# The order of partial sums, loads and last additions in a quantised graph layer with layer norms

## The diff under test

`sums` takes one half at a time and counts how many are left for its group, so the additions of a group can come in any order and each group has a semaphore of its own. The second half of own x is loaded ahead of the scan pieces and own adj behind all of them. The orders of the calls on TensorE, ScalarE and VectorE are new, with 28 `keep_awake` matmuls (they write into a bank that is not read, on constants) ahead of the first products in place of 30, and 16 behind them in place of 3. Tile 7 is normalised by ScalarE. The third group's last addition goes to GpSimd, and SyncE reads the flag ahead of the last store. The long lists of calls are cut below.

```diff
@@ -56,7 +56,7 @@
 HALF = P // 2
 
 
-BY_POOL = (0, 1, 2, 3, 7, 8, 9, 10)
+BY_POOL = (0, 1, 2, 3, 8, 9, 10)
 BY_ACT = tuple(i for i in range(TILES) if i not in BY_POOL)
...
@@ -86,8 +86,8 @@
 
         @block.sync
         def _(sp):
-            sync_fast(sp)
-            with sp.If(needed(sp)):
+            general_is_needed = sync_fast(sp, needed)
+            with sp.If(general_is_needed):
                 sync_general(sp)
...
-    summed, x1_ready, o_bn_written, o_stats = sem("summed"), sem("x1_ready"), sem("o_bn"), sem("o_stats")
+    summed = [sem(f"summed{g}") for g in range(G)]
+    x1_ready, o_bn_written, o_stats = sem("x1_ready"), sem("o_bn"), sem("o_stats")
...
@@ -272,15 +273,21 @@
         load_weight(0)
         load_weight(1)
         load_x(0)
+        load_x(1)
         load_scan(0)
         load_scan(1)
-        load_x(1)
-        load_adj()
         load_scan(2)
         load_scan(3)
-        for g in range(G):
+        load_adj()
+        def store(g):
             sp.wait_ge(res_ready[g], 1)
             sp.dma_start(out[g * P:(g + 1) * P, :], res[:, g, :]).then_inc(stored, 16)
+
+        for g in range(G - 1):
+            store(g)
+        general_is_needed = needed(sp)
+        store(G - 1)
+        return general_is_needed
...
+        left = [2 * TILES] * G
+
+        def sums(i, g, part):
             pe.wait_ge(support_ready, i + 1)
-            pe.wait_ge(lo_ready, i + 1)
-            for part in (hi, lo):
-                mm = pe.matmul(psum[:, g, :], part[:, i, g * P:(g + 1) * P], support[:, i, :],
-                               start=(i == 0 and part is hi), stop=(i == TILES - 1 and part is lo))
-            if i == TILES - 1:
-                mm.then_inc(summed, 1)
+            pe.wait_ge(hi_ready if part is hi else lo_ready, i + 1)
+            left[g] -= 1
+            mm = pe.matmul(psum[:, g, :], part[:, i, g * P:(g + 1) * P], support[:, i, :],
+                           start=(left[g] == 2 * TILES - 1), stop=(left[g] == 0))
+            if left[g] == 0:
+                mm.then_inc(summed[g], 1)
...
         w_sum_all()
-        keep_awake(pe, 16)
+        keep_awake(pe, 14)
         transposes(0)
-        keep_awake(pe, 4)
+        keep_awake(pe, 3)
         transposes(1)
+        keep_awake(pe, 3)
+        products(0)
+        transposes(2)
+        products(1)
         keep_awake(pe, 2)
-        products(0)
-        products(1)
-        keep_awake(pe, 3)
         bases(0)
-        transposes(2)
-        indices(0)
-        sums(0, 1)
         transposes(3)
         products(2)
-        sums(0, 0)
-        sums(1, 1)
-        sums(1, 0)
-        sums(0, 2)
-        sums(0, 3)
         products(3)
-        sums(1, 2)
-        sums(1, 3)
+        keep_awake(pe, 3)
+        indices(0)
+        keep_awake(pe, 7)
         bases(1)
-        sums(2, 0)
-        sums(2, 1)
-        sums(2, 2)
-        sums(3, 0)
-        sums(3, 1)
-        sums(3, 2)
-        sums(2, 3)
+        keep_awake(pe, 4)
+        sums(0, 0, hi)
+        sums(0, 1, hi)
+        sums(0, 2, hi)
+        sums(0, 3, hi)
+        sums(1, 0, hi)
+        sums(1, 1, hi)
+        sums(1, 2, hi)
+        sums(2, 0, hi)
+        sums(2, 1, hi)
         indices(1)
-        sums(3, 3)
+        sums(0, 2, lo)
+        sums(0, 1, lo)
+        sums(3, 0, hi)
+        sums(0, 0, lo)
...
+        sums(10, 2, lo)
+        sums(7, 2, hi)
+        sums(10, 2, hi)
+        sums(9, 2, lo)
+        sums(7, 2, lo)
+        sums(7, 3, hi)
+        sums(9, 3, hi)
+        sums(6, 3, hi)
+        sums(10, 3, hi)
+        sums(7, 3, lo)
+        sums(4, 3, lo)
+        sums(9, 3, lo)
+        sums(6, 3, lo)
+        sums(8, 3, lo)
+        sums(10, 3, lo)
+        sums(5, 3, lo)
+        sums(8, 3, hi)
...
@@ -479,49 +535,50 @@
         deviations(0)
         scale_weight(1)
         scale_weight(2)
-        sweep(0)
         scale_weight(3)
         copy_transposed(0)
+        deviations(1)
+        sweep(0)
+        copy_transposed(1)
         sweep(1)
-        copy_transposed(1)
         scale_products(0)
-        deviations(1)
+        copy_transposed(2)
         scale_products(1)
+        copy_transposed(3)
+        sweep(2)
+        sweep(3)
+        scale_products(2)
+        scale_products(3)
         upper_halves(0)
         upper_halves(1)
         upper_halves(2)
         upper_halves(3)
-        copy_transposed(2)
-        sweep(2)
-        copy_transposed(3)
-        sweep(3)
-        scale_products(2)
-        scale_products(3)
         upper_halves(4)
...
-            dve.wait_ge(summed, g + 1)
+            dve.wait_ge(summed[g], 1)
...
@@ -740,97 +797,96 @@
         statistics(1)
         aggregate(1)
         w_coefficients()
+        coefficients(0)
         scale_first_weight()
-        coefficients(0)
-        last_sweep = sweep(0)
-        last_sweep = sweep(1)
         statistics(2)
         aggregate(2)
-        counted_at = count_found(0, last_sweep)
         statistics(3)
         aggregate(3)
+        last_sweep = sweep(0)
+        coefficients(1)
+        last_sweep = sweep(1)
+        counted_at = count_found(0, last_sweep)
         bound_support(0)
         placed = place_found(0, counted_at)
-        coefficients(1)
+        bound_support(1)
         lanes_of(0, placed)
-        lower_halves(0)
-        bound_support(1)
-        lower_halves(1)
         last_sweep = sweep(2)
         index_of_found()
-        lower_halves(2)
-        maximum(1)
-        lower_halves(3)
         last_sweep = sweep(3)
-        maximum(2)
-        maximum(3)
         counted_at = count_found(1, last_sweep)
         bound_support(2)
         placed = place_found(1, counted_at)
         bound_support(3)
         lanes_of(1, placed)
+        lower_halves(0)
         statistics(4)
         aggregate(4)
-        lower_halves(4)
+        totalled = index_of_late()
+        maximum(1)
         coefficients(2)
-        totalled = index_of_late()
         statistics(5)
         aggregate(5)
-        lower_halves(5)
+        maximum(2)
+        lower_halves(1)
...
         over_one(totalled)
-        bound_support(9)
-        bound_support(10)
-        need_of_general()
         row_sum(0)
         row_statistics(0)
         row_aggregate(0)
         row_shift(0)
         row_sum(1)
+        need_of_general()
         row_statistics(1)
         row_aggregate(1)
         row_shift(1)
         row_sum(2)
         row_statistics(2)
         row_aggregate(2)
+        row_shift(2)
         row_sum(3)
-        row_shift(2)
         row_statistics(3)
         row_aggregate(3)
         row_above(3)
-        row_result(2)
         row_result(3)
...
@@ -914,10 +970,10 @@
             pool.tensor_scalar(wq[:, c, :], w_int[:, c, :], WGT_LEVELS, -WGT_LEVELS, ALU.min,
                                ALU.max).then_inc(wq_ready[c], 1)
 
+        normalise(0)
         clip(0)
-        normalise(0)
+        normalise(1)
         clip(1)
-        normalise(1)
         clip(2)
         clip(3)
         normalise(2)
@@ -929,12 +985,12 @@
         gather(4)
         gather(5)
         gather(6)
-        normalise(7)
         normalise(8)
         normalise(9)
         normalise(10)
         row_result(0)
         row_result(1)
+        row_result(2)
```

More of the change, by code:

```diff
@@ L254, in next_lower_halves, with sync_fast @@
                                  op1=ALU.subtract).then_inc(lo_ready, 1)
-    def sync_fast(sp):
+    def sync_fast(sp, needed):
         def load_scan(c):
@@ L310, in products @@
             mm.then_inc(product_ready, 1)
-        def sums(i, g):
+        left = [2 * TILES] * G
+        def sums(i, g, part):
             pe.wait_ge(support_ready, i + 1)
-            pe.wait_ge(lo_ready, i + 1)
-            for part in (hi, lo):
-                mm = pe.matmul(psum[:, g, :], part[:, i, g * P:(g + 1) * P], support[:, i, :],
-                               start=(i == 0 and part is hi), stop=(i == TILES - 1 and part is lo))
-            if i == TILES - 1:
-                mm.then_inc(summed, 1)
+            pe.wait_ge(hi_ready if part is hi else lo_ready, i + 1)
[4 more added lines that the diff above has]
+                mm.then_inc(summed[g], 1)
         def bases(n):
@@ L379, in tensor_fast @@
+        sums(0, 3, hi)
[4 more added lines that the diff above has]
+        sums(2, 1, hi)
+        indices(1)
+        sums(0, 2, lo)
+        sums(0, 1, lo)
+        sums(3, 0, hi)
+        sums(0, 0, lo)
+        sums(3, 1, hi)
+        sums(2, 2, hi)
+        sums(3, 2, hi)
+        sums(2, 3, hi)
+        sums(1, 3, hi)
+        sums(3, 3, hi)
+        sums(0, 3, lo)
         transposes(4)
+        sums(1, 0, lo)
+        sums(1, 1, lo)
+        sums(1, 2, lo)
@@ L380, in tensor_fast @@
+        sums(1, 3, lo)
         products(4)
         transposes(5)
-        sums(4, 0)
-        sums(4, 1)
-        sums(4, 2)
-        transposes(6)
-        products(5)
-        sums(4, 3)
+        sums(2, 0, lo)
+        sums(2, 1, lo)
+        sums(3, 0, lo)
+        sums(3, 1, lo)
```

(109 more changed lines are left out.)

## The program it belongs to

```python
h = jnp.maximum(_layernorm(x), 0.0)
# quantised layer: 4-bit activations, 3-bit-level weights
support = jnp.matmul(quantised(h), quantised(weight)); support = quantised(relu(support))
x = x + jnp.matmul(adj / s, support_q) * s * support_delta      # adj: 4096 x 4096, about 0.05% off the diagonal
h = jnp.maximum(_layernorm(x), 0.0)
x = x + L1(h)     # L1 is attention over listed pairs, masked by an aggregator matrix, self score 1e-07
```

## The kernel as it stood

| what | value |
|---|---|
| time, median of 3 runs (lowest, highest) | 80.15 us (79.98, 80.49) |
| the profiled execution: its own time | 79.93 us |
| its span, slowest core (all cores) | 77.0 us (74.4 to 77.0) |
| PE busy, weight loads apart | 49.3 us (64%) |
| DVE busy | 53.0 us (69%) |
| ACT busy | 36.7 us (48%) |
| POOL busy | 28.4 us (37%) |
| chain that ended last | PE 34%, DVE 27%, DMA 13%, POOL 7% |

### Profiler output for the unedited kernel

The page is one execution under the profiler, slowest core; times in us unless marked ns, Lnnn a source line. Parts: engine busy times, 40 slices in busy tenths (PEclk is TensorE's granted clock), DMA queues, the critical chain, the costliest instruction groups (busy, mean ns, idle before and its releaser), DMA issues.

```text
span 77.0 us, 965 instructions; the slowest of 8 cores (74.4 to 77.0 us)
## 1 busy us (share of the span) xinstructions
PE 49.3 (64%) x245; PEld 23.6 (31%) x245; DVE 53.0 (69%) x150; ACT 36.7 (48%) x80; POOL 28.4 (37%) x50
## 2 busy tenths in 40 slices
PE   0800049639990099999992759998968999960000
PEld 0400037235340065344331223543524344420000
DVE  0006459998719999921999989668999357799800
ACT  5100001899259169806138776579774503456000
POOL 6993500378101976860005850304451000642000
PEclk9999999999999755599999655599999999999965
DMA  0799999999999000089800699910000000033260
GB/s 0 128 265 215 202 290 303 324 316 411 379 312 374 26 0 13 2 221 249 324 21 0 136 258 260 390 51 0 4 0 0 9 0 0 9 136 132 72 226 4
DMA packets 2891, 11.66 MB, mean 152 GB/s; under 512 B 320, under 2 KB 320, under 8 KB 2496
## 3 DMA queue, kind: packets, MB, share of 16 engines
q1 hardware_dynamic: 1872, 7.87, 32.7%
q0 software_dynamic: 1008, 3.67, 15.9%
HBM read 10.49 MB, written 1.05 MB: 150 GB/s over the span
## 4 chain that ended last, share of the span: by engine, by line
PE 34%; DVE 27%; DMA 13%; POOL 7%; issue 6%; ACT 6%; SPq 1%; POOLq 0%; DVEq 0%; ACTq 0%
PE psum L308 15%; PE psum L316 13%; DMA x_in<-own_x 13%; POOL zq L847 6%; DVE x L698 4%; DVE o_bn L703 4%; DVE x_bn L552 3%; PE psum L298 3%; DVE x_cf L563 2%; DVE x_shift L565 2%; ACT xqT L428 2%; DVE in_lane L620 1%; DVE lo L253 1%; PE psum L333 1%; ACT zq L463 1%
## 5 line engine op out<-in xcount | busy, mean ns | idle before, releaser
L316 PE MATMUL psum<-support,hi 128*128 128x512 f16 x44 | 18.1, 412 | 1.2 <-DVE support L571 1.2
L316 PE MATMUL psum<-support,lo 128*128 128x512 f16 x44 | 17.9, 408 | 0.0
L308 PE MATMUL psum<-wq,xqT 128*128 128x512 f16 x44 | 15.0, 481 | 1.0 <-ACT xqT L428 0.9
L852 POOL DMA_INDIRECT late_in<-nodes,index x7 | 8.0, 1138 | 9.4 <-DVE index L679 6.7
L298 PE MATMUL psum<-ident,zq 128*128 128x128 f16 x44 | 5.7, 270 | 8.4 <-POOL zq L847 7.1
L435 ACT ACTIVATE sr<-psum,sc 128x512 uint16<-128x512 f32 x11 | 7.6, 687 | 6.9 <-PE psum L308 6.8
L428 ACT ACTIVATE xqT<-psum,byte_top 128x512 f16<-128x512 f16 x11 | 7.5, 685 | 5.1 <-PE psum L298 4.7
L287 PE MATMUL psum<-ones,ident 128*128 128x256 f16 x33 | 7.6, 405 | 1.8 <-POOL ident L876 1.8
L298 PEld LDWEIGHTS psum<-ident,zq 128*128 128x128 f16 x44 | 3.9, 121 | 12.9 <-POOL zq L847 9.0
L847 POOL TENSOR_SCALAR zq<-x_in,x_cf,x_shift 128x512 uint8<-128x512 f32 x4 | 5.0, 1258 | 6.0 <-DVE x_shift L565 5.9
L308 PEld LDWEIGHTS psum<-wq,xqT 128*128 128x128 f16 x44 | 4.9, 120 | 7.2 <-issue 3.3
(11 more groups left out here) (95 smaller groups left out, 81.1 us busy)
## 6 DMA issues: line engine op xcount, KB each, us to landing
scan<-adj_scan SPq DMA_DIRECT2D x2, 1024.0 KB, 16.1
scan<-adj_scan SPq DMA_DIRECT2D x2, 768.0 KB, 16.9
x_in<-own_x SPq DMA_DIRECT2D x2, 512.0 KB, 12.3
adj_in<-own_adj SPq DMA_DIRECT2D x1, 1024.0 KB, 17.0
out<-res SPq DMA_DIRECT2D x4, 256.0 KB, 2.5
par_w<-scalars_weight SPq DMA_DIRECT2D x1, 514.0 KB, 5.6
par_w<-scalars_weight SPq DMA_DIRECT2D x1, 512.0 KB, 7.5
late_in<-nodes,index POOLq DMA_INDIRECT x7, 6.2
```

The lines of the kernel that those rows point to most:

```text
L308: mm = pe.matmul(psum[:, I_BANK + i % 2, :], xqT[:, i % 2, c, :], wq[:, c, :], start=(c == 0), stop=(c == FT - 1))
L316: mm = pe.matmul(psum[:, g, :], part[:, i, g * P:(g + 1) * P], support[:, i, :], start=(i == 0 and part is hi), stop=(i == TILES - 1 and p ...
L852: pool.indirect_dma_start(late_in[:, k, :], None, nodes[:, :], bass.IndirectOffsetOnAxis(ap=index[:, k:k + 1], axis=0)).then_inc(gathered[ ...
```

## Timing with the edit

New time over old: 0.909, so faster.

The kernel after takes 72.94 us (median of 6 runs, 72.08 to 73.94), the kernel before 79.96 us in the 6 runs beside them. The ratio is 0.909 with a 95% interval of 0.900 to 0.918, so it is about 7.3 us faster.

The account below looks back on a forecast made before the run. It took the second indices, gathers of tiles 7 to 10 and the work TensorE and VectorE share on them to bound the kernel: 80.15 - 2.0 - 1.0 - 0.2 + 0.4 = 77.35 us, predicted as 77.4 us, range 75.0 to 79.8 us.

Parts of the forecast that it names:

- What bounds the kernel: Last scan pieces, second indices, gathers of tiles 7 to 10, then work on those tiles, shared by TensorE and VectorE.
- the fourth gather would start about 6 us earlier: Fourth gather, at 41.02 us before: about 6 us earlier with adj behind the scan and the second count ahead of sums.
- Most of that can't reach the end: From 36 to 54 us only idle time, TensorE 3.4 and VectorE 2.3 us, is recoverable; 2.0 us taken of the gather's gain.
- a later first phase: First index phase: the only thing added on the path, put at 0.4 us.
- only hides late lower halves: Sums on TensorE: starting them from upper halves alone only hides late lower halves; given no term.
- The end: After the last matmul: group 2 earlier and the third result's addition on GpSimd take 0.37 and 0.68 us off, 1.0 us.
- The flag read ahead of the last store: Earlier flag read: removes perhaps 0.2 us, an estimate no row settles.
- The way to the other side: Sums wait for adj, TensorE idles, low clock costs 4.1 us: about 81.4 us; chance 0.10 for slower by over 1%.

## Review

### Why the prediction was right in direction and wrong in size

The main cause of the outcome: both index phases, and with them all seven gathers, start earlier (the first gather by 3.4 us, the fourth by 8.1 us), and no in-order queue behind them holds up the tiles that they bring. In the old kernel those two things alone (own x loaded first, the second count, index matmuls, tile 3's products and the second indices earlier, and ScalarE's deviation of a gathered tile ahead of the next tile's upper half) gave 5.3 us of the 7.3 us, with the halves still in pairs, own adj in its old place, the old end and no added matmuls on constants. The last of these edits, ScalarE's, was worth 3.3 us, part of it by way of TensorE's clock: on the four cores where TensorE had been busy for 1.27 to 2.02 of the 4 us from 36 us on and was then granted a clock of 0.57 to 0.64 (from 40 to 48 us), the first row sum came 3.2 to 5.2 us earlier, on the three with 1.00 all along 0.7 to 2.4 us. In the new kernel, holding back the first three gathers by 2.9 us cost 4.8 us, and the second count put behind twelve sums cost 2.6 us.

- What bounds the kernel was named as the second indices and gathers, then the tiles that TensorE and VectorE share. That was right, but half of it. The first three gathers were not mentioned; in the new kernel they proved as critical as the last four.
- That the fourth gather would start about 6 us earlier: 8.1 us measured, right in kind.
- The step that failed was "Most of that can't reach the end", with 2.0 us for the term. All of it did: the first row sum came 8.35 us earlier. The idle time to be recovered was counted from 36 to 54 us, 2.3 us on VectorE. But the wait that the earlier count ends, 2.98 us of idle time ahead of `place` at 36.21 us, lies almost wholly outside that stretch, and so does more: from 28 us to the first row sum VectorE was idle for 7.64 us in the old kernel and for 1.38 us in the new one, which is 6.26 of the 8.35 us. The other 2.09 us are work that no longer stands between those two points: 26.97 us of it before, 24.88 us after. Ahead of 28 us VectorE is now busy for 18.08 us instead of 16.96 us, 1.12 us more; its sweeps of the last two scan pieces (1.21 and 0.94 us) started at 27.64 and 30.78 us and now start at 24.23 and 25.84 us. So the second fault was to take work as fixed to its stretch.
- That nothing is added but a later first phase, 0.4 us: it came earlier, with own x loaded ahead of the scan. The first gather starts at 26.20 instead of 29.62 us on the slowest core, as a median over the cores at 25.02 instead of 27.93 us.
- That starting sums from upper halves alone "only hides late lower halves", and so has no term: put back in pairs in the new kernel the halves cost 3.0 us. The first sum then starts at 33.06 instead of 28.50 us on the slowest core, 30.41 instead of 27.23 us as a median, and the granted clock falls with it.
- The end, 1.0 us for the third result on GpSimd and the earlier row sum: it got 0.46 us longer. From the first row sum to the last result the new kernel takes 10.67 us, the old 10.21 us. The 0.37 us between the last matmul and the last row sum of the old kernel was no wait, since VectorE was at work on the group before:

```profile
68.89 0.18 DVE L707 BATCH_NORM_AGGREGATE o_mv<-o_bn 128x2 f32<-128x6 f32 x1
68.99 0.72 DVE L698 SCALAR_TENSOR_TENSOR x<-psum,out_scale,x_in 128x512 f32<-128x512 f32 x1
```

  The 0.68 us of the addition are gone from VectorE, but row group 2's shift now stands ahead of the last row sum, so that this starts 2.37 us behind the one before it instead of 1.61 us, and the last h takes 0.83 instead of 0.49 us. From the first to the last row sum it is 7.13 instead of 6.38 us, from there to the end of the last result 3.54 instead of 3.83 us. These parts were read from the two traces, not run apart.
- The flag read ahead of the last store, 0.2 us: nothing. From the end of the last result to the end of the span it is 4.27 us with the read ahead of the store and was 4.18 us with it behind. With that the two spans are accounted for: 8.35 us less 0.46 and 0.09 us is 7.80 us, and they are 77.0 and 69.2 us.
- The way to the other side (sums wait for adj, TensorE idles, the low clock costs 4.1 us) did not come about: the granted clock from 28 to 54 us rose from 0.78 to 0.95. Without the fourteen matmuls on constants it was 0.87, at a cost of about 1.4 us, and the kernel was still 5.9 us ahead of the old one. By core it was 0.76 to 0.84 in the old kernel, 0.93 to 1.00 in the new one and 0.87 to 0.97 without these matmuls, so that run does not go back to the old level. The old kernel with the second count alone moved ahead of most sums, whose slowest core was granted 0.95 in that stretch, ran no faster than the old one at 0.78, so a better clock alone gives nothing; it carries part of the gain once the waits are out, as ScalarE's order showed.

The parts are not to be added: those taken out of the new kernel one at a time sum to more than 7.3 us (4.8, 2.6, 3.0, 1.4, 0.9), and those put into the old kernel one on top of the other gave 0, 1.6, 2.0 and 5.3 us in all. What stays open is how the remaining 2 us divide between the halves apart, the place of adj, the matmuls on constants and the other new orders, and how much of each part comes by way of the clock.

ScalarE's part rests on its queue being worked off in order. The Trainium skill, "PSUM — Partial Sum Buffer", section "Engine vs sequencer instructions", says that the queues of ScalarE, VectorE and GpSimd are strict FIFO. The traces agree: in the old kernel with the second indices brought forward, the deviation of tile 4 ran at 38.65 us, directly behind an upper half that had waited 2.98 us for its gather.

### What to carry to other kernels

A gain on a chain shows at the end only when the next holder behind it is out of the way too: follow the chain to the next in-order queue, and look there for a ready instruction that stands behind one that waits for a transfer. Count recoverable idle time over the whole way from the moved event to the end, including the idle time that the event itself ends, not over a stretch that begins behind it. When one wait is removed and the time stands still, read which wait has grown before the theory is dropped; here three steps gave 0, 1.6 and 2.0 us in all, and a fourth brought them to 5.3 us. A wait that leaves TensorE idle can be paid twice, once as the wait and once as a lower clock behind it. And compare starts between two traces over all cores: the slowest cores alone gave 3.56 us for a gather that had moved by 2.5 us.

### What the runs showed of the hardware

- An operation of VectorE took longer while GpSimd added two tensors. The last `h`, 128x512, took 0.83 us in the new kernel, where it starts at 63.11 us and GpSimd's addition runs from 62.40 to 63.66 us. It took 0.49 us in the old kernel, and also in the new one with both halves together, where that addition (66.10 to 67.36 us) was over before `h` began at 67.45 us.
- GpSimd was stretched too. Normalising tiles 2 and 3 took it 3.48 us in the old kernel, from 24.80 us on, beside VectorE's `in_lane`, `node_in_half` and two `lo` (all with two inputs, between 24.54 and 27.72 us), and 1.53 us in the new one. The Trainium skill, "SBUF — State Buffer", section "SBUF: two separate sides", says that VectorE and GpSimd share a pair of ports which one of them holds for a whole instruction, when VectorE's has two inputs in SBUF and GpSimd's reads SBUF, or when VectorE's runs in a mode that uses two ports. The normalisations agree with this. The `h` has one tensor as input, and no row shows in which mode it ran. It agrees in direction only: a full lock would have let it start at 63.66 us and end at 64.15 us at the earliest, and it ended at 63.94 us.
- The landing of a gather differs much from core to core: in one execution the upper half of tile 5, which waited for it, started at 35.55 us on core 5 and at 37.37 us on core 2.
- TensorE's clock can fall by a wait elsewhere. In the same execution TensorE was busy on core 2 for 1.62 of the 4 us from 36 us on, at a granted clock of 1.00, and was then granted 0.57 from 40 to 48 us, mostly the lower of its two levels. With ScalarE's order changed and nothing else it was busy for 2.58 us on that core and then granted 1.00.
